# Where ScalarE's single-row DMAs stand among its copies and activations

## The diff under test

The same 128 row DMAs and four loads of offsets are issued for each tile, in other places of ACT's program. The last batch's offsets are loaded between L482 and L485 instead of behind L485. The next fetch's first offsets, with the wait for `ids_ready`, move from behind the gate's exponential to ahead of the copy of gT. The 16 DMAs between the copy of gT and the gate's exponential go elsewhere. DMAs between two steps, in program order:

| ACT's stretch | before | after |
|---|---|---|
| L482 to L485 | none | load, 2 |
| L485 to first GELU | load, 9 | 13 |
| first GELU to copy of h1T | none | 3 |
| copy of h1T to second GELU | 7 | 6 |
| second GELU to ELU | none | 6 |
| ELU to copy of gT | none | 2, load |
| copy of gT to gate's exponential | 16 | none |
| gate's exponential to copy of mmT | load, 28 | 32, load |
| copy of mmT to category copies | 4, load | 14 |
| category copies to square root | none | 4 |
| square root to image GELU | 4 | 3 |
| image GELU to copy of xT | none | 1 |
| copy of xT to next tile's L482 | 28, load, 32 | 10, load, 32 |

```diff
--- before.py
+++ after.py
@@ -423,84 +423,95 @@
                     act.dma_start(col_bytes[j][p:p + 1, :], table_bytes[:, bass.ds(offsets[k], 4 * D)]
                                   ).then_inc(act_rows_landed[j][q], 16)
 
-            def early(i, j, rows_of=None):
+            def early(i, j, to=None, offsets=None):
 
                 n = value(act, SLOTS * i + j + 1)
-                if rows_of is not None:
-                    act.wait_ge(ids_ready, value(act, SLOTS * rows_of[0] + rows_of[1] + 1))
-                    act.sem_inc(act_rows_begun, 1)
-                    to = rows_of[1]
-                    offsets = load_offsets(to, 0)
-                    load_rows(to, 0, offsets, 0, 28)
+                if to is not None:
+                    load_rows(to, 0, offsets, 0, 32)
+                    offsets = load_offsets(to, 1)
 
                 act.wait_ge(mmT_ready, n)
                 nc.scalar.copy(mmT[:], ps_x[:, 0:P]).then_inc(mmT_copied, 1)
-                if rows_of is not None:
-                    load_rows(to, 0, offsets, 28, 32)
-                    offsets = load_offsets(to, 1)
+                if to is not None:
+                    load_rows(to, 1, offsets, 0, 14)
 
                 act.wait_ge(cate_rows_ready, n)
                 nc.scalar.copy(mix[:, j, 1:3, 0, :], ps_cate[:, 0:2 * D].rearrange("p (n d) -> p n d", n=2))
                 nc.scalar.copy(xT[:, 0:2, :], ps_cate[:, 2 * D:4 * D].rearrange("p (n d) -> p n d", n=2)
                                ).then_inc(cate_rows_copied, 1)
+                if to is not None:
+                    load_rows(to, 1, offsets, 14, 18)
 
                 act.wait_ge(meanvar_ready, n)
                 nc.scalar.activation(ln_std[:], ln_mv[:, 1:2], ACT.Sqrt, bias=ln_eps[:, 0:1]).then_inc(std_ready, 1)
-                if rows_of is not None:
-                    load_rows(to, 1, offsets, 0, 4)
+                if to is not None:
+                    load_rows(to, 1, offsets, 18, 21)
                 act.wait_ge(img_pre_ready, n)
                 nc.scalar.activation(mix[:, j, 4, 0, :], img_pre[:], ACT.Gelu).then_inc(img_ready, 1)
+                if to is not None:
+                    load_rows(to, 1, offsets, 21, 22)
                 act.wait_ge(idimgT_ready, n)
                 nc.scalar.copy(xT[:, 2:4, :], ps_x[:, 2 * P:4 * P].rearrange("p (n s) -> p n s", n=2)
                                ).then_inc(idimgT_copied, 1)
                 bring_table(ACT.Exp)
-                if rows_of is not None:
-                    load_rows(to, 1, offsets, 4, 32)
+                if to is not None:
+                    load_rows(to, 1, offsets, 22, 32)
                     offsets = load_offsets(to, 2)
-                    load_rows(to, 2, offsets, 0, 32)
-
-            def hidden_layers(i, j, rows_of=None):
+                    load_rows(to, 2, offsets, 0, ACT_BATCHES[2][1] - ACT_BATCHES[2][0])
+
+            def hidden_layers(i, j, to=None, offsets=None):
 
                 n = value(act, SLOTS * i + j + 1)
-                if rows_of is not None:
-                    to, q = rows_of[1], len(ACT_BATCHES) - 1
-                    offsets = load_offsets(to, q)
-                    load_rows(to, q, offsets, 0, 9)
+                if to is not None:
+                    load_rows(to, 3, offsets, 2, 15)
                 act.wait_ge(h1_pre_ready, n)
                 nc.scalar.activation(h1[:], ps_h1[:], ACT.Gelu).then_inc(h1_ready, 1)
+                if to is not None:
+                    load_rows(to, 3, offsets, 15, 18)
                 act.wait_ge(h1T_ready, n)
                 nc.scalar.copy(h1T[:].rearrange("p k s -> p (k s)"), ps_h1[:]).then_inc(h1T_copied, 1)
-                if rows_of is not None:
-                    load_rows(to, q, offsets, 9, 16)
+                if to is not None:
+                    load_rows(to, 3, offsets, 18, 24)
                 act.wait_ge(h2_pre_ready, n)
                 nc.scalar.activation(ps_h2, ps_h2, ACT.Gelu).then_inc(h2_ready, 1)
-                return None if rows_of is None else offsets
+                if to is not None:
+                    load_rows(to, 3, offsets, 24, 30)
 
             def tile(i, j, first, last):
                 n = value(act, SLOTS * i + j + 1)
+                next_rows = None if first or (last and j == SLOTS - 1) else 1 - j
                 act.wait_ge(histT_ready, n)
                 nc.scalar.copy(xT[:, 4, :], ps_x[:, 0:P]).then_inc(histT_copied, 1)
+                offsets = None
+                if next_rows is not None:
+                    offsets = load_offsets(next_rows, 3)
+                    load_rows(next_rows, 3, offsets, 0, 2)
 
                 act.wait_ge(e_shifted, n)
                 nc.scalar.activation(att[:], leaky, ACT.Exp).then_inc(att_exp_ready, 1)
-                offsets = None
                 if not first:
-                    offsets = hidden_layers(*preceding(i, j), None if last and j == SLOTS - 1 else following(i, j))
+                    hidden_layers(*preceding(i, j), next_rows, offsets)
                     bring_table(ACT.Exp)
 
                 act.wait_ge(v_ready, n)
                 nc.scalar.activation(elu_e[:], v, ACT.Relu, scale=-1.0).then_inc(negpart_ready, 1)
                 act.wait_ge(negpart_ready, n)
                 nc.scalar.activation(elu_e[:], elu_e[:], ACT.Exp, scale=-1.0).then_inc(elu_exp_ready, 1)
+                if next_rows is not None:
+                    load_rows(next_rows, 3, offsets, 30, 32)
+                if not last:
+                    act.wait_ge(ids_ready, value(act, SLOTS * (i + 1) + j + 1))
+                    act.sem_inc(act_rows_begun, 1)
+                    offsets = load_offsets(j, 0)
                 act.wait_ge(gT_ready, n)
                 nc.scalar.copy(gT[:].rearrange("p n s -> p (n s)"), ps_gs[:, 0:NODES * P]).then_inc(gT_copied, 1)
-                if offsets is not None:
-                    load_rows(1 - j, len(ACT_BATCHES) - 1, offsets, 16, BATCH)
 
                 act.wait_ge(se_a_ready, n)
                 nc.scalar.activation(se_e[:], se_a[:], ACT.Exp, scale=-1.0).then_inc(se_e_ready, 1)
-                if not last or j + 1 < SLOTS:
-                    early(*following(i, j), None if last else (i + 1, j))
+                if not last:
+                    early(*following(i, j), j, offsets)
+                elif j + 1 < SLOTS:
+                    early(*following(i, j))
 
             early(0, 0)
             over_tiles(act, tile)
```

## The program it belongs to

```python
id_feat = item_emb[item_id]
y = item_mm @ mm_w + mm_b                       # then layer norm, img_feat = gelu(y)
hist_feat = where(item_seq == 0, 0, item_emb[item_seq]).sum(1) / cnt
x = stack([zeros, like_feat, view_feat, id_feat, img_feat, hist_feat], 1)
hp = einsum('bni,hio->bnho', x, gnn_W)
e = leaky_relu(ei + ej)                         # from hp and gnn_a
h_new = softmax(e) applied to hp
gnn_feat = elu(h_new + x)
w = sigmoid(relu(gnn_feat.mean(-1) @ se_w1 + se_b1) @ se_w2 + se_b2)      # the gate
s = gnn_feat * w[..., None]
vid = einsum('bfd,fde->bfe', s[:, :F - 1], bi_W)
p = stack([vid[:, i] * s[:, j] for i < j])
c = concatenate([gnn_feat, p])                  # 21 * 128 wide
h1 = gelu(bn(c @ mlp_w1 + mlp_b1)); h2 = gelu(bn(h1 @ mlp_w2 + mlp_b2))
out = sigmoid(h2 @ mlp_w3 + mlp_b3)
```

## Baseline

| | before |
|---|---|
| time, median of 3 | 9020.22 us (9017.63 to 9083.02) |
| profiled execution: its own time, span of its profile | 9020.5 us, 9018.2 us |
| busy: PE, PE weight loads | 4891.8 us (54%), 2567.2 us (28%) |
| busy: DVE, ACT, POOL | 4737.9 us (53%), 1715.9 us (19%), 5934.3 us (66%) |
| chain that ended last: ACT's queue (ACTq) | 52%, of which L423 (a row's DMA) 42%, L414 (offsets into registers) 9% |
| chain: issue, PE, ACT, DVE, POOL | 15%, 13%, 11%, 9%, 1% |
| idle time of ACT before the copy at L482, and what ended most of it | 2716.7 us over 128, issue 2692.0 us |
| idle time of PE before its first use of that copy (L730), and what ended most of it | 1695.1 us over 1280 matmuls, ACT's copy at L482 1624.3 us |
| granted TensorE clock, mean | 0.737 of full speed |

### Its profile

The page is one execution under the profiler, slowest core; times in us unless marked ns, Lnnn a source line. Parts: engine busy times, 40 slices in busy tenths (PEclk is TensorE's granted clock), DMA queues, the critical chain, the costliest instruction groups (busy, mean ns, idle before and its releaser), DMA issues.

```text
span 9018.2 us, 115939 instructions
## 1 busy us (share of the span) xinstructions
PE 4891.8 (54%) x14593; PEld 2567.2 (28%) x14593; DVE 4737.9 (53%) x5654; ACT 1715.9 (19%) x2819; POOL 5934.3 (66%) x6281
## 2 busy tenths in 40 slices
PE   3555555555555555555555555555555555555556
PEld 2222222222222222222222222222222222222223
DVE  4555555554555555555555555555555545555555
ACT  1212112121111112121111112121111211111122
POOL 7766666666666666666666666666666666666663
PEclk8777777777777777777777777777777777777777
DMA  3222222222222222222222222222222222222221
GB/s 88 57 50 51 50 51 48 50 51 50 49 50 50 50 50 49 50 50 51 50 49 50 50 52 48 50 50 50 51 49 50 51 51 49 49 50 50 51 49 30
DMA packets 347761, 456.71 MB, mean 51 GB/s; under 512 B 189324, under 2 KB 243479, under 8 KB 346935
## 3 DMA queue, kind: packets, MB, share of 16 engines
q0 software_dynamic: 200768, 411.57, 18.9%
q1 hardware_dynamic: 107024, 21.85, 1.6%
q10 hardware_dynamic: 39142, 16.48, 0.8%
HBM read 449.28 MB, written 0.07 MB: 50 GB/s over the span
## 4 chain that ended last, share of the span: by engine, by line
ACTq 52%; issue 15%; PE 13%; ACT 11%; DVE 9%; POOL 1%; DMA 0%; DVEq 0%; SPq 0%; POOLq 0%
ACTq L423 42%; ACTq L414 9%; PE ps_gs L790 4%; DVE ps_gs L667 2%; PE ps_h L771 2%; PE ps_gs L808 2%; ACT L452 2%; ACT L402 2%; DVE mix L660 2%; DVE g L679 1%; ACT L470 1%; PE ps_hp L730 1%; ACT elu_e L494 1%; PE ps_gs L784 1%; ACT elu_e L492 1%
## 5 line engine op out<-in xcount | busy, mean ns | idle before, releaser
L377 POOL DMA_INDIRECT rows<-in_item_emb,ids_use x6274 | 5933.6, 946 | 2984.7 <-issue 1878.2
L771 PE MATMUL ps_h<-w_sb,pairT 128*128 128x512 f32 x3840 | 2052.6, 679 | 7.2
L730 PE MATMUL ps_hp<-gnn_sb,xT 128*128 128x128 f32 x1280 | 369.3, 383 | 1695.1 <-ACT xT L482 1624.3
L607 DVE TENSOR_REDUCE rows<-rows 128x128 f32<-128x5376 f32 x128 | 1176.0, 9188 | 20.1 <-DMA rows<-in_item_emb,ids_use 20.1
L771 PE MATMUL ps_h<-w_sb,gT 128*128 128x512 f32 x1536 | 1014.7, 798 | 113.7 <-ACT gT L496 113.7
L771 PEld LDWEIGHTS ps_h<-w_sb,pairT 128*128 128x128 f32 x3840 | 787.2, 220 | 966.5 <-issue 853.4
L667 DVE TENSOR_REDUCE ps_gs<-mix 128x768 f32<-128x4608 f32 x128 | 1027.7, 8029 | 4.4
L634 DVE COPY scores<-ps_hp 128x40 f32<-128x40 f32 x128 | 25.5, 199 | 1828.0 <-PE ps_hp L732 1812.2
L730 PEld LDWEIGHTS ps_hp<-gnn_sb,xT 128*128 128x128 f32 x1280 | 244.1, 238 | 1759.6 <-ACT xT L482 1661.9
L796 PE MATMUL ps_x<-ident,mix 128*128 128x128 f32 x128 | 60.8, 475 | 950.9 <-DVE mix L629 950.9
L482 ACT COPY xT<-ps_x 128x128 f32<-128x128 f32 x128 | 33.9, 265 | 2716.7 <-issue 2692.0
(11 more groups left out here) (109 smaller groups left out, 5339.6 us busy)
## 6 DMA issues: line engine op xcount, KB each, us to landing
mix<-in_item_emb SPq DMA_DIRECT2D x16384, 0.5 KB
rows<-in_item_emb ACTq DMA_DIRECT2D x16128, 0.5 KB
rows<-in_item_emb,ids_use POOLq DMA_INDIRECT x6274
mm_sb<-in_item_mm SPq DMA_DIRECT2D x128, 64.0 KB
w_sb<-in_mlp_w ACTq DMA_DIRECT2D x1, 5376.0 KB, 27.9
ids_raw<-in_ids SPq DMA_DIRECT2D x128, 25.5 KB
row_no<-in_ids SPq DMA_DIRECT2D x128, 1.0 KB
cates_sb<-in_cates SPq DMA_DIRECT2D x128, 11.0 KB
```

The source lines that it names most:

```text
L377: return nc.gpsimd.indirect_dma_start(out=dst, out_offset=None, in_=item_emb, in_offset=bass.IndirectOffsetOnAxis(ap=ids_use[:, j, column: ...
L607: nc.vector.tensor_reduce(rows[:, j, L, :], rows[:, j, 0:FIRST_ROWS, :].rearrange("p l d -> p d l"), AX.X, ALU.add).then_inc(rows_a_summed, 1)
L730: nc.tensor.matmul(ps_hp[:, m * D:(m + 1) * D], xT[:, m, :], gnn_sb[:].rearrange("p h o -> p (h o)"), start=True, stop=True)
L771: return nc.tensor.matmul(ps_h1[:], lhsT, w1_sb[:, k, :], start=False, stop=stop)
```

## On the chip

New time over old: 0.894, so faster.

The changed kernel takes 8092.06 us (median of 4, 8079.14 to 8111.06), the kernel before 9051.62 us (median of 4): ratio 0.894, 95% interval 0.889 to 0.899. The profiled execution took 8095.59 us, its span is 8093.3 us, or 63.2 us for each tile in place of 70.5.

What follows compares the result with a forecast made beforehand. The prediction took ACT's program order to bound the kernel. Its terms came together to about 6.5 us of 70.5 for each tile, over some 126 tiles 820 us, giving 8220 us, range 8080 to 8450.

Steps and rivals of the forecast that it cites:

- What can be won is waiting time that holds no DMA: Waits for the scores (2.76 us) and before the copy of gT (2.62 us): each takes some 2.6 us of ACT's work.
- about 4 us sooner on balance: Gate's exponential: it now follows the copy of gT, so it runs about 4 us sooner.
- the last stretch: Stretch with the row of 54 DMAs: loses 18 DMAs, or 5.8 us, a little of it hidden under table loads before.
- The six DMAs behind the second GELU: Second GELU to ELU: six DMAs (1.9 us) put the ELU some 0.6 us later.
- Four more DMAs ahead of the copy of mmT: Gate's exponential to copy of mmT: four DMAs more, so that copy gains about 2.5 us.
- 14 DMAs in place of four and a load: Copy of mmT to category copies: leaves 1.2 to 1.8 us of the gain at the category copies.
- The way to a slower kernel: DMAs ahead of ELU and square root cancel the gains: 9050 us; chances 0.05 within 1%, 0.03 slower by over 1%.
- POOL's gathers: POOL waits 9.49 us for ids per tile; gathers need about 61 us and don't yet bind at 64.

## Review

### Why the prediction was right

The main cause: ACT's queue sets the pace, its work in a tile (128 row DMAs and four loads of offsets) stayed the same, and the change put two loads and four DMAs into two waits that had held nothing, the wait for the scores ahead of the attention's exponential and the wait for gT. With only these two emptied again, and all else as changed, the kernel took 9005.15 us, 0.997 of the time before (interval 0.992 to 1.001), where the change has 0.894. With only the wait for gT emptied the ratio was 0.934, with only the wait for the scores 0.956. By the traces the two waits are worth 5.88 of the 7.41 us won in a tile; the rest of what the emptied run lost is time of PE, told below.

Point by point:

- "What can be won is waiting time that holds no DMA": right, and shown by the three runs just told. Emptied together, the two waits lengthen ACT's walk by 5.88 us in a tile (2.97 to the first GELU, 2.91 to the copy of mmT); the change had won 7.41 of 70.11. The prediction put some 2.6 us into each.
- The gate's exponential was to come "about 4 us sooner on balance": so it did, 4.0 us measured from the tile's first copy (the stages up to it went from 26.72 to 22.74 us). The prediction took this as a place in ACT's walk and let the later stretches take some of it back, and that was the right way to count. As a gain of its own it is worth little or nothing: the kernel before with only the 16 DMAs moved from in front of the gate's exponential to right behind it took 9285.93 us, 1.030 of before, and the changed kernel with 16 DMAs put back in front of the exponential 8132.21 us, 0.900 (0.896 to 0.905, beside 0.889 to 0.899 for the change). ACT comes to the next copy that PE waits for behind the same DMAs, wherever the exponential stands among them, and PE was mostly busy in the meantime.
- The mis-sized terms: the prediction had 6.5 us a tile, the traces have 7.4. Its own last two terms, 1.2 to 1.8 us left at the category copies and 5.8 us from the last stretch, make 7.0 to 7.6; that 6.5 remain rests on a "little" that it doesn't size, and 820 us off 9020 are 8200, not 8220. The six DMAs behind the second GELU were to put the ELU some 0.6 us later in the tile; it came 0.15 us later. Four more DMAs ahead of the copy of mmT were to take 1.5 us of the gate's 4; they took 0.97. And 14 DMAs in place of four and a load were to leave 1.2 to 1.8 us at the category copies; 2.26 were left. The last stretch, 5.8 us less of which "a little was hidden", gave 5.89. Between the category copies and the last stretch 0.73 us were lost, for which the sum had no term: 2.26 less 0.73 and 5.89 make the 7.4. So the closeness is in part luck: what the sum left out took back part of what it had put too low.
- The way to a slower kernel, DMAs ahead of the ELU and of the square root that cost as much as the rest gives back: these stretches did grow, by 1.40 and 0.62 us, far less than the 7.41 us won. The sum counted the first (six DMAs, 1.9 us) and not the second.
- POOL's gathers were not to bind yet: right, but it is close. Its wait for ids fell from 1106.4 to 164.0 us in all; about 61 us of gathers stand in a tile of 63.2.

What the prediction had no term for is TensorE's clock, which works on the same places: a longer wait for ACT was followed by matmuls at the lower clock in three runs. With the 16 DMAs moved behind the gate's exponential in the kernel before, PE idled 3.58 us ahead of four matmuls that then took 3.45 us at 0.50 of full speed, in place of 1.88; before it had idled 1.68 us. The stretch of ACT that waits for these matmuls, from the copy of mmT to the category copies, took 3.87 us in the tiles where the clock stayed at full speed, and 5.72 us in the others, which were 32 of 55; before there were six of 57. That makes 0.89 us in a tile on average, about half of that run's loss of 1.67 us by its trace. The clock was read from the rows; no run changed it by itself.

The same holds for PE's second layer, taken with the copies between its parts. With both waits empty PE idled 3.63 us ahead of it on average, was granted 0.52 of full speed in it, and it took 7.03 us; after the change these were 1.13 us, 0.79 and 5.54 us, before it 1.84 us, 0.72 and 5.88 us. So the run with both waits empty loses some 1.15 us to PE that the kernel before didn't lose, and its tile is still 0.25 us shorter; by these numbers about 1.4 of the 7.41 us that the change won came from elsewhere than the two waits, such as the DMAs under the wait for h1T and under table loads. That is an estimate, and how it divides among them was not tried.

The Trainium skill, "Perfetto Trace Analysis", section "What 'DMA-bound' means", counts among the ways of being DMA-bound an issuing engine whose own track is solid with DMA slices. The trace agrees: 44% of the chain is the issue of ACT's row DMAs, while ACT's busy share is 21%. The Trainium skill, "DMA: Bandwidth & Descriptors", section "Issuing engines are not separate DMA queues", says that the time on the sequencer to start a DMA is usually small beside the DMA itself; no row here gives the time of one such DMA by itself, but beside the tile the issue was not small: 36 DMAs and a load held ACT's queue for 14.06 us on end, in a tile of 63.2.

### What to carry to other kernels

Where an engine's queue of issued DMAs leads the chain, walk its program in order, list the waits that hold no work, and fill those; a DMA moved from one full stretch to another won nothing here, even though it stood right in front of an exponential on which DVE, and PE behind it, waited. Loads of registers fill such a wait as well as DMAs do. To see whether a freed operation was a cause, free it alone: the trace shows it coming sooner either way.

### What the runs showed of the hardware

Moving 16 DMAs from in front of the gate's exponential to right behind it made the kernel before 3% slower. PE ended sooner, idled for 3.58 us in place of 1.68, and the next matmuls ran at 1.2 GHz, so that four of 128x512 took 3.45 us and not 1.88; in the next tile it idled 3.01 us and kept 2.4 GHz. In the changed kernel, with the load and two DMAs taken out of the wait for the scores, the same showed in PE's second layer, where 4.33 us of idle time were followed by a granted clock of 0.50 over 6.6 us; in the changed kernel itself 1.33 us were followed by 0.68. The Trainium skill, "TensorE: Matmul & The Clock Gate", section "HAM oscillation — how this bites in real kernels", tells of waits between blocks of matmuls after which the array starts at the low clock again. The rows with 3.58 and 4.33 us agree; the one with 3.01 us, after which the clock stayed up, shows that not every wait of about this length did it here.

A load of 32 offsets into registers costs ACT's queue 2.2 us (median 2.23 over 504), as much as seven row DMAs at 0.32 us; four of them in each tile are 10% of the chain after.

ACT's queue also stood still once in each pass of the loop, that is, in every second tile, between the branch that ends the pass and ACT's next instruction: 2.5 us in the median of 62, and 155 us in all after the change, 157 us before. In the changed kernel one of these lies between 36 DMAs that end at 4095.94 and the history copy at 4098.88. No run tried to change it, and its cause stays open.
